# Layer 0 inside the search phase, and attention's normalisation with layer 3's tables as one pipeline over tiles

### Which function is being tuned?

```python
def reference(x, src, dst, edge_type_8, ...):
    # layer 0: one neighbour per node (the last that is written), then a dense product
    agg = zeros_like(x).at[src].set(h[dst]);  L0 = concat((h, agg)) @ W.T + b
    # layer 1: per relation the mean of messages, times W_rel, plus the root; gelu, layer norm
    # layer 2: attention of 4 heads over the incoming edges
    ex = exp(e - m[dst]);  denom = segment_sum(ex, dst)
    L2 = segment_sum(ex / safe(denom)[dst] * z[src], dst)
    # layer 3
    h = prelu(x @ W_pre + b_pre, alpha_pre);  m = h @ W_mp + b_mp
    agg = segment_sum(m[src], dst)
    L3 = relu((prelu(agg, alpha_mp) + h) @ W_post + b_post)
    h = maximum(layernorm(x), 0);  x = x + L0(h)      # and so on for L1, L2, L3
    return x
```

### What does the change do?

Layer 0 is moved into the search phase: its gathers start there when the normed rows are stored, its weights are loaded and transposed during the search, the transposes read Hh and the gathered rows without copies, and the loop is unrolled over 49 tiles. add_attention, p3 and m3 become one phase, unrolled, in which each engine's step s works on several tiles at different stages. Half of the heads are scaled on ScalarE, the biases are added by TensorE products with one row, and the sums are cleared in parts. The new lines and the order of calls:

```diff
-        layer0(env)
         with Sums(env, "b1"):
             layer1_tables(env)
             layer1_sums(env)
         till_1.close()
         with Sums(env, "b2", WZ):
             attention(env)
-            add_attention(env)
-        till_2.close()
-        with Sums(env, "b3"):
             layer3_tables(env)
+            env["sums"] = env["sums"][:, :, :].rearrange("p t d -> p (t d)")[:, 0:NT * D].rearrange(
+                "p (t d) -> p t d", d=D)
             layer3_sums(env)
...
+                sp.wait_ge(ready, 1)
+                sp.dma_start(wn, A["L0_gnn_W"].rearrange("(a p) d -> p a d", p=P)).then_inc(wl, 16)
...
+                pool.wait_ge(put, 80)
+                for n, (a, b) in enumerate(batches):
+                    pool.wait_ge(last, n + 1)
+                    for t in range(a, b):
+                        wait(pool, turned, t - AG + 1)
+                        pool.indirect_dma_start(out=ag[:, t % AG, :], out_offset=None, in_=env["h_d"][:, :],
+                                                in_offset=bass.IndirectOffsetOnAxis(
+                                                    ap=env["last_dst"][:, t:t + 1], axis=0)).then_inc(gs[t % AG], 16)
...
+                    chain(v.tensor_tensor(num[:, a:b], num[:, a:b], none[:, a:b], ALU.max))
+                    v.tensor_copy(env["last_dst"][:, a:b], num[:, a:b]).then_inc(last, 1)
+                def add_rows(t):
+                    u, x = t % 2, tile_of(X, t)
+                    v.wait_ge(products, t + 1)
+                    chain(v.tensor_tensor(res[:, u, :], psO[u][:, 0:D], bias[:, :], ALU.add))
+                    v.tensor_tensor(x, x, res[:, u, :], ALU.add).then_inc(added, 1)
+                    v.wait_ge(added, t + 1)
+                    v.bn_stats(tile_of(env["stats"], t), x).then_inc(st1, 1)
...
+                    if n == 5:
+                        for k in range(2):
+                            v.wait_ge(wt, k + 1)
+                            v.tensor_copy(wT[:, :, k * P:(k + 1) * P], pw[:, :].rearrange("p (k q) -> p k q", q=P))\
+                                .then_inc(wc, 1)
                     find(n, a, b)
-                chain(v.tensor_tensor(num[:, :], num[:, :], none[:, :], ALU.max))
-                chain(v.tensor_copy(env["last_dst"][:, :], num[:, :]))
+                v.wait_ge(hn, NT)
+                v.wait_ge(wl, 32)
+                for t in range(RT):
+                    add_rows(t)
+                v.wait_ge(st1, RT)
+                sc1.dve(v)
...
+                for t in range(RT):
+                    act.wait_ge(turned, t + 1)
+                    wait(act, products, t - 1)
+                    act.copy(flat(rowsT[:, t % 2, :, :]), pt[t % 2][:, :]).then_inc(copied, 1)
+                sc1.act(act)
...
+                pe.wait_ge(wl, 32)
+                for a in range(2):
+                    wait(pe, wc, a)
+                    for k in range(4):
+                        last = pe.transpose(pw[:, k * P:(k + 1) * P], wn[:, a, k * P:(k + 1) * P], ident[:, :])
+                    last.then_inc(wt, 1)
+                def turn_rows(t):
+                    pe.wait_ge(hn, t + 1)
+                    pe.wait_ge(gs[t % AG], 16 * (t // AG + 1))
+                    wait(pe, copied, t - 1)
+                    for k in range(4):
+                        rows = Hh[:, t, k * P:(k + 1) * P] if k < 2 else ag[:, t % AG, (k - 2) * P:(k - 1) * P]
+                        last = pe.transpose(pt[t % 2][:, k * P:(k + 1) * P], rows, ident[:, :])
+                    last.then_inc(turned, 1)
+                turn_rows(0)
+                pe.wait_ge(wc, 2)
+                for t in range(RT):
+                    if t + 1 < RT:
+                        turn_rows(t + 1)
+                    pe.wait_ge(copied, t + 1)
+                    wait(pe, added, t - 1)
+                    for k in range(4):
+                        last = pe.matmul(psO[t % 2][:, 0:D], rowsT[:, t % 2, k, :], wT[:, k, :], start=(k == 0),
+                                         stop=(k == 3))
+                    last.then_inc(products, 1)
...
-def layer0(env):
...
-def add_attention(env):
...
+TB = 7
+NORM, TURN, OUT1, SHAPED, TURN2, OUT2 = TB, TB, TB + 1, TB + 2, TB + 3, TB + 4
...
 def layer3_tables(env):
...
+            def _(pool):
+                for n in range(RT // TB):
+                    a, b = n * TB * WZ, min((n + 1) * TB * WZ, NT * D)
+                    pool.wait_ge(added, TB * (n + 1))
+                    pool.memset(words[:, a:b], 0.0).then_inc(clear, 1)
+                pool.memset(words[:, RT * WZ:NT * D], 0.0).then_inc(clear, 1)
...
+            def _(sp):
+                for t in range(RT):
+                    sp.wait_ge(ready, t + 1)
+                    sp.dma_start(env["m_t"][t * P:(t + 1) * P, :], o[:, t % 3, :]).then_inc(stored[t % 3], 16)
...
+            def _(v):
...
+                def add_rows(t):
+                    x = tile_of(X, t)
+                    s = tile_of(sums, t).rearrange("p (h f) -> p h f", h=H)
+                    c(v.tensor_tensor(ot[:, t % 3, half:D].rearrange("p (h f) -> p h f", f=F), s[:, H // 2:H, 0:F],
+                                      rec[:, t, H // 2:H].unsqueeze(2).to_broadcast([P, H // 2, F]), ALU.mult))
+                    v.wait_ge(heads, t + 1)
+                    v.tensor_tensor(x, x, ot[:, t % 3, :], ALU.add).then_inc(added, 1)
+                    v.wait_ge(added, t + 1)
+                    v.bn_stats(tile_of(env["stats"], t), x).then_inc(st, 1)
...
+                def shape(t):
+                    v.wait_ge(product, t + 1)
+                    prelu(v, c, tile_of(Hh, t), psA[t % 2][:, 0:D], alpha[:, :], tmp[:, t % 2, :]).then_inc(shaped, 1)
+                v.memset(one[:, :], 1.0).then_inc(const, 1)
+                v.wait_ge(ld, 80)
+                for s in range(RT + SHAPED):
+                    if s < RT:
+                        if s % TB == 0:
+                            weights(s // TB)
+                        add_rows(s)
+                        if s % TB == TB - 1:
+                            variance(s // TB)
+                    if SHAPED <= s:
+                        shape(s - SHAPED)
+                    if s < RT and s % TB == TB - 1:
+                        scales(s // TB)
...
+                def head_rows(t):
+                    act.wait_ge(weight, t // TB + 1)
+                    wait(act, added, t - 2)
+                    for h in range(H // 2):
+                        last = act.activation(ot[:, t % 3, h * F:(h + 1) * F], sums[:, t, h * (F + 1):h * (F + 1) + F],
+                                              ACT.Copy, scale=rec[:, t, h:h + 1])
+                    last.then_inc(heads, 1)
+                def roots(n):
+                    r = slice(n * TB, (n + 1) * TB)
+                    act.wait_ge(summed, n + 1)
+                    act.activation(std[:, r], var[:, r], ACT.Sqrt, bias=env["eps_c"][:, 0:1]).then_inc(rooted, 1)
+                def norm(t):
+                    act.wait_ge(scaled, t // TB + 1)
+                    wait(act, turned, t - 1)
+                    normed(env, act, rows[:, t % 2, :], t).then_inc(normed3, 1)
+                def copy(t):
+                    act.wait_ge(turned, t + 1)
+                    wait(act, product, t - 1)
+                    act.copy(flat(rowsT[:, t % 2, :, :]), psT[t % 2][:, 0:D]).then_inc(copied, 1)
+                def copy2(t):
+                    act.wait_ge(turned2, t + 1)
+                    wait(act, product2, t - 1)
+                    act.copy(flat(rowsT2[:, t % 2, :, :]), psU[t % 2][:, 0:D]).then_inc(copied2, 1)
+                def m_rows(t):
+                    act.wait_ge(product2, t + 1)
+                    wait(act, stored[t % 3], 16 * (t // 3))
+                    act.copy(o[:, t % 3, :], psM[t % 2][:, 0:D]).then_inc(ready, 1)
+                for s in range(RT + OUT2 + 1):
+                    if s < RT:
+                        head_rows(s)
+                    if 0 <= s - OUT2 - 1 < RT:
+                        m_rows(s - OUT2 - 1)
+                    if 0 <= s - OUT2 < RT:
+                        copy2(s - OUT2)
+                    if 0 <= s - OUT1 < RT:
+                        copy(s - OUT1)
+                    if s % TB == TB - 1 and s < RT:
+                        roots(s // TB)
+                    if 0 <= s - NORM < RT:
+                        norm(s - NORM)
+            def _(pe):
...
+                def turn(t):
+                    pe.wait_ge(normed3, t + 1)
+                    wait(pe, copied, t - 1)
+                    for k in range(2):
+                        last = pe.transpose(psT[t % 2][:, k * P:(k + 1) * P], rows[:, t % 2, k * P:(k + 1) * P], ident[:, :])
+                    last.then_inc(turned, 1)
+                def first_product(t):
+                    pe.wait_ge(copied, t + 1)
+                    wait(pe, shaped, t - 1)
+                    pe.matmul(psA[t % 2][:, 0:D], one[:, :], b1[:, :], start=True, stop=False)
```

(193 more changed lines are left out.)

### What did one profiled run look like?

How to read it: one execution, slowest core, us unless ns; L and a number is a source line. 1 busy time by engine, 2 the same in 40 slices (tenths; PEclk the granted TensorE clock), 3 DMA queues, 4 the chain that set the end, 5 groups by cost and what they waited for, 6 DMA issues and landing times. The chain is left out here.

```text
span 4339.6 us, 63449 instructions
## 1 busy us (share of the span) xinstructions
PE 3191.9 (74%) x10630; PEld 1859.9 (43%) x10631; DVE 2932.3 (68%) x7863; ACT 1220.1 (28%) x3590; POOL 2716.1 (63%) x2875
## 2 busy tenths in 40 slices
PE   3099997777777777657777777775687777777777
PEld 2074443444444444334444444442454444434443
DVE  9676663666666666668888888888735555555555
ACT  0223332222222222245555555553430000000000
POOL 0440313777777777677777777772037777777776
PEclk9999998878778887766766666776887777777777
DMA  2323443333333333344444444441033333333333
GB/s 76 102 74 145 167 159 131 110 112 111 111 111 110 111 112 111 101 131 130 134 135 134 129 135 135 129 134 45 5 103 110 111 111 110 111 111 111 109 112 99
DMA packets 202111, 491.26 MB, mean 113 GB/s; under 512 B 53598, under 2 KB 93650, under 8 KB 201898
## 3 DMA queue, kind: packets, MB, share of 16 engines
q0 software_dynamic: 133616, 366.39, 29.9%
q1 hardware_dynamic: 68282, 122.91, 8.1%
HBM read 408.30 MB, written 86.13 MB: 114 GB/s over the span
## 5 line engine op out<-in xcount | busy, mean ns | idle before, releaser
L1703 DVE TENSOR_TENSOR b_sums<-b_sums,a_ps 128x256 f32 x1764 | 742.0, 421 | 514.8 <-PE a_ps L1710 490.1
L1669 POOL DMA_INDIRECT a_G<-m_t,a_r_idx x882 | 838.9, 951 | 329.0 <-issue 245.3
L1669 POOL DMA_INDIRECT Hh<-rel_t,a_r_idx x882 | 839.6, 952 | 324.9 <-issue 233.2
L1285 POOL DMA_INDIRECT Hh<-z_t,at_r_idx x882 | 858.4, 973 | 270.3 <-issue 229.2
L1710 PE MATMUL a_ps<-a_G,a_S 128*128 128x256 f32 x1764 | 743.3, 538 | 270.4 <-DVE a_S L1695 127.0
L1710 PE MATMUL a_ps<-Hh,a_S 128*128 128x256 f32 x1764 | 699.5, 497 | 301.8 <-issue 129.3
L1583 PE MATMUL at_ps<-Hh,at_S 128*128 128x260 f32 x1764 | 793.7, 571 | 168.7 <-DVE b_sums L1413 117.3
L1710 PEld LDWEIGHTS a_ps<-a_G,a_S 128*128 128x128 f32 x1764 | 381.3, 253 | 608.2 <-DVE a_S L1695 245.3
L1710 PEld LDWEIGHTS a_ps<-Hh,a_S 128*128 128x128 f32 x1764 | 341.0, 230 | 610.9 <-issue 268.3
L1583 PEld LDWEIGHTS at_ps<-Hh,at_S 128*128 128x128 f32 x1764 | 372.0, 261 | 342.2 <-issue 143.3
L1413 DVE TENSOR_TENSOR b_sums<-b_sums,at_ps 128x260 f32 x882 | 373.0, 423 | 118.0 <-DVE b_sums L1413 52.8
(11 more groups left out here) (366 smaller groups left out, 3570.7 us busy)
## 6 DMA issues: line engine op xcount, KB each, us to landing
rel_t<-t_o SPq DMA_DIRECT2D x98, 512.0 KB, 2.6
at_drow<-item_ldst_d SPq DMA_DIRECT2D x49, 576.0 KB
Hh<-rel_t,a_r_idx POOLq DMA_INDIRECT x882, 2.8
Hh<-z_t,at_r_idx POOLq DMA_INDIRECT x882
a_G<-m_t,a_r_idx POOLq DMA_INDIRECT x882, 2.8
z_t<-a_o SPq DMA_DIRECT2D x49, 132.0 KB, 1.9
h_d<-Hh SPq DMA_DIRECT2D x5, 1280.0 KB, 5.3
m_t<-m_o SPq DMA_DIRECT2D x50, 128.0 KB, 1.7
```

What stands on the lines that cost most here:

```text
L1285: pool.indirect_dma_start(out=G[:, b, k, :], out_offset=None, in_=env["z_t"][:, :], in_offset=bass.IndirectOffsetOnAxis(ap=r_idx[:, b, k:k ...
L1669: pool.indirect_dma_start(out=self.G[:, k, :], out_offset=None, in_=self.table[:, :], in_offset=bass.IndirectOffsetOnAxis(ap=self.r_idx[:, ...
L1703: v.tensor_tensor(to, to, self.ps[k % NS][:, :], ALU.add).then_inc(self.added, 1)
```

### How fast was the old version?

| what | us |
|---|---|
| time, median of 3 (4336.45 to 4339.2) | 4336.85 |
| the profiled execution, and its span | 4341.35, 4339.6 |
| busy: PE / DVE / POOL / ACT | 3191.9 / 2932.3 / 2716.1 / 1220.1 |
| last of five stores of h_d: issued about 202.5, median time to landing | 5.3 |
| layer 0: first DMA, first gather, last scale | 208.34, 209.43, 341.3 |
| attention's last selection on ACT; add_attention's table load and root on ACT | 2991.6; 3002.0, 3064.3 |
| p3: first and last row copy on ACT | 3066.3, 3141.4 |
| m3: first row copy on ACT | 3145.6 |
| layer 3's sums: first DMA | 3215.33 |

### Faster or slower?

New time over old: 1.0521, so slower.

The kernel takes 4562.72 us (median of 4, 4560.84 to 4563.14) against 4336.65 us before: ratio 1.0521, 95% interval 1.0507 to 1.0535. It is 226 us slower.

| stretch (us) | before | after | difference |
|---|---|---|---|
| start to the last scale of layer 0 | 341.3 | 323.0 | -18.3 |
| from there to attention's last selection on ScalarE | 2650.7 | 2649.2 | -1.5 |
| from there to the first load of layer 3's sums | 223.3 | 465.7 | +242.4 |
| layer 3's sums | 1124.3 | 1122.9 | -1.4 |

What follows compares the result with a forecast made beforehand. ScalarE and TensorE taking turns were to pace the new pipeline: 44 full steps of 4.75 us (209 us) plus 20 and 24 us make 253 against 213 us. Net 4336.9 - 20 + 40 = about 4357 us, range 4318 to 4384 us.

Steps and rivals of the forecast that it cites:

- 20 us saved in layer 0: Layer 0: gathers start at about 207 us, first transposes no longer wait for weights, one tile and loop seams go; 20 us saved.
- 40 us lost in the new pipeline: Stages from attention's end to layer 3's sums: 253 us against 213 us, so 40 us lost.
- take turns: New pipeline: ScalarE (1.5 us) and TensorE (3.1 us) alternate in each step instead of overlapping, with 0.15 us of hand-over.
- TensorE's share of a step: New pipeline: four transposes (0.44 us) and six products at about 0.45 us each, 3.1 us in all.
- the rest of the sum: New pipeline, beside the 44 full steps of 209 us: loading and first tiles 20 us, filling and emptying 24 us.
- loading and the first tiles: Start of the new pipeline: loading and the first seven tiles on VectorE, an estimated 20 us.
- filling and emptying: Both ends of the new pipeline, outside its 44 full steps: 24 us.
- A one-row bias product: TensorE in the new pipeline: a bias product of one row costs as much as a full one, about 0.45 us.
- The rival that was named: New pipeline: TensorE alone paces at about 3.2 us a tile, some 190 us, kernel about 4294 us; faster by over 0.2%: 0.18.

### Why was the prediction right in direction and wrong in size?

The forecast was 4357 us, between 4318 and 4384 us: some 20 us saved in layer 0 and 40 us lost in the new pipeline. The kernel took 4562.7 us.

The main cause of the loss is TensorE's granted clock in the new pipeline. The biases of layer 3's tables became products with one row on TensorE, and with them the clock stayed at 0.50 for the whole stage, where it had been 0.94 to 0.95. With the same products over 128 rows, and nothing else changed but the loads of the bias rows, the clock was 1.00 and the kernel took 4364.9 us instead of 4562.7 us: 198 us. By the steps of 7.16 us (one row) and 3.03 us (128 rows) without waits, and an estimated 5.98 us for 128 rows at the lower clock, some 70% of that is the clock; the rest is the longer time that one-row products and what stands next to them took at that same lower clock.

Point by point:

- Layer 0 was to save 20 us, because its gathers and transposes start earlier and the loop's seams go. With that part alone the kernel took 4322.1 us against 4341.8 us: 19.7 us. Right.
- The two engines were to take turns in each step of the new pipeline, because ScalarE begins a step with the rows that TensorE's last product makes, and ends it with the norm for which TensorE's next step waits. Right: TensorE stood idle for 1.51 us in a step, and turning ScalarE's order round closed the gap and took the kernel to 4479.2 us, some 83 us less.
- TensorE's share of a step was to be 3.1 us, and a step 4.75 us. This is the term that failed. It was priced with rows of layer 0, where the granted clock was 1.00; in the pipeline it was 0.50 and TensorE's share took 7.4 us, a step 8.93 us, and the stage from its first load to that of layer 3's sums 455.8 us. With the bias products over 128 rows a step took 4.76 us and the stage 256.6 us, against 4.75 us and 253 us in the forecast: the rest of the sum stood. Of its two terms that were only estimated, loading and the first tiles took 19.1 us there (from the first load at 2982.01 to the first transposes at 3001.11 us) against 20 us, and filling and emptying the 28 us that are left against 24 us.
- A one-row bias product was taken to cost as much as a full one. That looked only at its own time, and even that was short: at the lower clock a one-row bias product held TensorE for 1.15 us (3170.26 to 3171.41 us in the changed kernel), one of 128 rows for 0.86 us (3003.20 to 3004.06 us in the run with 128 rows). What mattered more was the clock of every other product in the stage.
- The rival that was named, ScalarE getting ahead so that TensorE alone sets the pace, was given 4294 us. With the order turned round that is what happened, yet the kernel took 4479.2 us, since the clock stayed at 0.50; only with the 128-row bias products as well did it come to 4282.8 us. The range to 4384 us allowed for turn-taking but not for another clock.

The Trainium skill, page "TensorE: Matmul & The Clock Gate", Part 1 (The HAM clock gate), says that the throttled state is the default and that activity releases it, set by how busy TensorE has been. Taken as busy time, the trace doesn't agree: with the order turned round the profile shows TensorE busy for 100.00 of 100 us at a clock of 0.50, and with 128-row bias products busy for 67.75 of 100 us at 1.00; the busy time of its weight loads, 59.68 and 53.12 of 100 us, doesn't order the two either. The measurement decides here. By that rule, so taken, the changed kernel's pipeline, busy for 82 to 83 of 100 us, would have had the higher clock too, and the kernel would have come out nearer to the forecast of 4357 us.

The merging itself wasn't the mistake. With both causes taken away the kernel took 4282.8 us against 4341.8 us, 59 us less, of which layer 0 is 20 us and the pipeline 39 us.

What stays open: why the one-row products have this effect. Other row counts, and the pipeline with no bias products at all, weren't run, so it isn't shown whether one-row products keep the clock down or merely don't count towards raising it, nor whether the idle time of the weight loads behind them has a part in it.

### What carries over to other kernels?

A duration of TensorE holds only at the granted clock of the stretch that it was read from; before using it in a new stage, ask what in that stage differs from the stretch, the rows of its products among it, and read the clock by stretches and not as a mean over the span. If a bias is to be added on TensorE, the same sum over 128 rows (the bias in each row, times 1/128) took less time here than one row, 0.86 against 1.15 us at the lower clock, and the clock was 1.00. Whether adding it on VectorE, as the kernel before did, would be better still in this pipeline wasn't tried. In a pipeline over tiles let an engine do first in its step what others wait for, and last what waits for them.

### What did the runs show of the hardware that was not expected?

- With one-row bias products TensorE, busy without gaps for 200 us, had a granted clock of 0.50; with 128 rows in these products, a third of all but the transposes, and the same order of work it had 1.00, and with 128 rows it had 1.00 even where it idled 1.5 us in each 4.76 us.
- Weight loads of 128 rows behind a one-row product weren't overlapped with it as they were behind a full one: 33.2 us of idle time before the loads of 40 tiles, 0.83 us for each pair, at a clock of 0.50; with 128 rows it was 3.5 us for 34 tiles, 0.10 us for each pair, at 1.00.
